# Projection stage of an attention and ternary-MLP block: from a loop over groups to one pipeline of 96 slots

## The diff under test

The loop over groups and slots becomes one loop over 96 slots and a tail, on every engine. What a slot hands on is taken up one slot or more later: rows of slot u are read by DVE in u+1, rounded by ACT in u+2, their low part is made by DVE in u+3 and stored in u+4. Chunk n starts in slot 15n//8, whatever its group: parts in u, sum in u+1, mean in u+3, DVE's six steps in u+4, widened in u+6. Statistics, roots, normalisation, transposes and splits of the next group start 10 to 2 slots ahead. ACT instead of DVE normalises (an Identity with scale and bias) and unloads V; V's bias is added by one more matmul per V tile. The weights come as one V part and four q/k parts, and the first slots need the V part alone. The chunk buffers are four instead of three; half a group of ternary weights is stored at a time. The diff is cut, and of the old loops nothing is repeated:

```diff
@@ -134,14 +134,38 @@
 def project(nc, K, S, x, w_qkv, b_qk, b_v, rope, w_mlp):
     cols = QPG * G
...
     SLOTS = TPG + QKT
+    CHUNKS = NG * QPG
     PJ = 4
     EB = 4
...
+    WB = 4
+    HALVES = 2
+    KPH = QPG // HALVES
+    BROWS = 33
+    BIAS = 16 * DMA
+    LAST = NG * SLOTS + 5
+    STATS, MEAN, ROOT, APPLY, TURN, HIGH, LOW = 10, 9, 7, 5, 3, 2, 2
+    assert KT * 3 * D == 2 * cols
+    chunk_at = {15 * n // 8: n for n in range(CHUNKS)}
+    def started(u):
+        return None if u < 0 else chunk_at.get(u)
+    def tile_of(u):
+        return (u // SLOTS, u % SLOTS) if 0 <= u < NG * SLOTS else (None, None)
+    def rows_of(u):
+        g, s = tile_of(u)
+        return (g, s - TPG) if g is not None and s >= TPG else (None, None)
+    def next_group(u, lead):
+        g, s = divmod(u + lead, SLOTS)
+        return g if s == 0 and 0 < g < NG else None
     ctx = ExitStack()
     with ctx:
...
+            load_x(0)
+            w = w_qkv.rearrange("p (k n) -> p k n", k=KT)
+            sp.dma_start(v_drawn, w[:, :, 2 * D:3 * D]).then_inc(wv_loaded, DMA)
+            for k in range(KT):
+                sp.dma_start(drawn(k), w[:, k, 0:2 * D]).then_inc(wqk_loaded[k], DMA)
+            sp.dma_start(bv[:, :], b_v.broadcast_to([BROWS, D])).then_inc(bv_loaded, DMA)
+            load_rope(0)
...
+            for u in range(LAST + 5):
+                g, s = u // SLOTS, u % SLOTS
+                if s == 1 and 2 <= g + 1 < NG:
+                    load_weights(g + 1)
+                    load_rope(g + 1)
+                if s == 4 and g + 2 < NG:
+                    load_x(g + 2)
+                gv, t = tile_of(u - 2)
+                if gv is not None and t < TPG:
+                    sp.wait_ge(v_read, TPG * gv + t + 1)
+                    sp.dma_start(S["v"][TPG * gv + t], vt[t][:, :]).then_inc(v_stored[t], DMA)
+                if s == 3 and g < NG:
+                    sp.wait_ge(xlo_ready, TPG * (g + 1))
+                    sp.dma_start(S["xn"][g, 0], x_hi[g % 2][:, :, :].bitcast(F32)).then_inc(xn_stored[g % 2], DMA)
+                    sp.dma_start(S["xn"][g, 1], x_lo[g % 2][:, :, :].bitcast(F32)).then_inc(xn_stored[g % 2], DMA)
+                ge, e = rows_of(u - 4)
+                if ge is not None and e % 2:
+                    store_rows(ge, e - 1)
+                    store_rows(ge, e)
+                n = started(u - 8)
+                if n is not None and n % KPH == KPH - 1:
+                    i = n // KPH
+                    sp.wait_ge(wqo_ready, n + 1)
+                    half = slice(i % HALVES * KPH * G, (i % HALVES + 1) * KPH * G)
+                    sp.dma_start(S["wt"][i // HALVES][:, half], wqo[:, half].bitcast(F32)).then_inc(wqo_stored[i % HALVES], DMA)
...
+                elif step == 4:
+                    if g >= 1:
+                        dve.wait_ge(xn_ready, 2 * g)
+                    own.later(dve.reciprocal(rstd[:, :], r4[:, :]))
                 else:
...
+                    dve.scalar_tensor_tensor(out=nmr[:, :], in0=mv[:, :, 0], scalar=-1.0, in1=rstd[:, :],
+                                             op0=ALU.mult, op1=ALU.mult).then_inc(rstd_ready, 1)
...
+            dve.wait_ge(w_hi_ready, 1)
+            dve.tensor_tensor(w_lo[:, :, 2 * D:3 * D], v_drawn, w_hi[:, :, 2 * D:3 * D].bitcast(F32),
+                              ALU.subtract).then_inc(w_split, 1)
+            dve.wait_ge(bvr_set, 2)
+            dve.wait_ge(bvh_ready, 1)
+            dve.tensor_tensor(bvr[HD:BROWS, :], bv[HD:BROWS, :], bvh[HD:BROWS, :].bitcast(F32),
+                              ALU.subtract).then_inc(bvr_ready, 1)
             for t in range(2):
                 x_low(0, t)
...
+            for k in range(KT):
+                dve.wait_ge(w_hi_ready, k + 2)
+                for ab in range(2):
+                    last = dve.tensor_tensor(kept(w_lo, k, ab), halves(k, ab), kept(w_hi, k, ab).bitcast(F32),
+                                             ALU.subtract)
+                last.then_inc(w_split, 1)
+            dve.wait_ge(bias_loaded, BIAS)
+            for u in range(LAST + 4):
+                g, s = tile_of(u)
+                gr, e = rows_of(u - 1)
+                gl, f = rows_of(u - 3)
+                n = started(u - 4)
+                lows = gl is not None and f % 2
+                stats_g, mean_g = next_group(u, STATS), next_group(u, MEAN)
+                root_g, root_h = next_group(u, ROOT), next_group(u, ROOT - 1)
+                low_g = next_group(u, LOW)
+                if n is not None:
+                    ternary(n, 0)
+                if s in (0, 1):
+                    x_low(g, s + 2)
+                if lows:
+                    low(gl, f - 1)
+                if n is not None:
+                    ternary(n, 1)
+                if gr is not None:
+                    straight(gr, e)
+                if n is not None:
+                    ternary(n, 2)
+                if root_g is not None:
+                    norm_root(root_g, 0)
+                if root_h is not None:
+                    norm_root(root_h, 3)
+                if gr is not None:
+                    crossed(gr, e)
+                if n is not None:
+                    ternary(n, 3)
+                if mean_g is not None:
+                    norm_mean(mean_g)
+                if root_g is not None:
+                    norm_root(root_g, 1)
+                if root_h is not None:
+                    norm_root(root_h, 4)
+                if gr is not None and e % 2:
+                    turned(gr, e - 1)
+                if n is not None:
+                    ternary(n, 4)
+                if stats_g is not None:
+                    norm_stats(stats_g)
+                if root_g is not None:
+                    norm_root(root_g, 2)
+                if root_h is not None:
+                    norm_root(root_h, 5)
+                if gr is not None and e % 2:
+                    turned(gr, e)
+                if n is not None:
+                    ternary(n, 5)
+                if low_g is not None:
                     for t in range(2):
...
+                        x_low(low_g, t)
+                if lows:
+                    low(gl, f)
...
+            def norm_apply(g, half):
+                b = g % 2
+                act.wait_ge(rstd_ready, g + 1)
+                for t in (2 * half, 2 * half + 1):
+                    last = act.activation(xg[b][:, t, :], xg[b][:, t, :], ACT.Identity, bias=nmr[:, t:t + 1],
+                                          scale=rstd[:, t:t + 1])
+                last.then_inc(xn_ready, 1)
+            def unload_v(g, t):
+                act.wait_ge(v_ready, TPG * g + t + 1)
+                if g >= 1:
+                    act.wait_ge(v_stored[t], g * DMA)
+                act.activation(vt[t][:, :], pj[(SLOTS * g + t) % PJ][:, :], ACT.Copy).then_inc(v_read, 1)
...
+            def chunk_parts(n):
+                g, k, j = n // QPG, n % QPG, n % WB
+                if k == 0:
+                    act.wait_ge(wq_loaded[g % 2], (g // 2 + 1) * DMA)
+                if n >= WB:
+                    act.wait_ge(wo_ready, n - WB + 1)
+                src = wq[g % 2][:, k * G:(k + 1) * G]
+                act.activation(wb[j][:, :], src, ACT.Copy)
+                act.activation(wg[j][:, :], src, ACT.Sign)
+                act.activation(wa[j][:, :], src, ACT.Abs).then_inc(wa_ready, 1)
+            def chunk_mean(n):
+                act.wait_ge(qsum_ready, n + 1)
+                if n >= 2:
+                    act.wait_ge(wo_ready, n - 1)
+                act.activation(wm[n % 2][:, :], qs[n % 2][:, :], ACT.Copy, scale=1.0 / QGROUP).then_inc(wm_ready, 1)
+            def widen(n):
+                g, k = n // QPG, n % QPG
+                if k % KPH == 0 and g >= 1:
+                    act.wait_ge(wqo_stored[k // KPH], g * DMA)
+                act.wait_ge(wo_ready, n + 1)
+                act.activation(wqo[:, k * G:(k + 1) * G], wo[n % WB][:, :], ACT.Copy).then_inc(wqo_ready, 1)
...
             act.wait_ge(var_ready, 1)
             act.activation(sd[:, :], ve[:, :], ACT.Sqrt).then_inc(sd_ready, 1)
...
+            act.wait_ge(wv_loaded, DMA)
+            act.activation(w_hi[:, :, 2 * D:3 * D], v_drawn, ACT.Copy).then_inc(w_hi_ready, 1)
+            for half in range(2):
+                norm_apply(0, half)
+            act.wait_ge(bv_loaded, DMA)
+            act.activation(bvh[:, :], bv[:, :], ACT.Copy).then_inc(bvh_ready, 1)
+            act.wait_ge(bvr_set, 2)
+            act.activation(bvr[0:1, :], bv[0:1, :], ACT.Copy).then_inc(bvr_ready, 1)
             for t in range(2):
                 x_high(0, t)
...
+            for k in range(KT):
+                act.wait_ge(wqk_loaded[k], DMA)
+                for ab in range(2):
+                    last = act.activation(kept(w_hi, k, ab), halves(k, ab), ACT.Copy)
+                last.then_inc(w_hi_ready, 1)
+            for u in range(LAST + 4):
+                g, s = tile_of(u)
```

(245 more changed lines are left out.)

64 lines of the change are left out of this document (2 added, 62 removed).

## The computation

```python
xn = _layernorm(x)                                   # x: 1 x 4096 x 512, f32
# attention, 16 heads of 32
qkv = jnp.einsum('bsd,ed->bse', xn, w_qkv) + b_qkv
q, k, v = split(qkv)                                 # per head
q = q * cos + _rotate_half(q) * sin
k = k * cos + _rotate_half(k) * sin
out = softmax(causal(q @ k.T / sqrt(32))) @ v
# MLP, on the same xn
def ternary_quant(w_fp32, g=64):
    w = w_fp32.astype(jnp.bfloat16)
    w_g = w.reshape(-1, g)
    scale = jnp.clip(jnp.mean(jnp.abs(w_g), axis=-1, keepdims=True), 1e-08, None)
    q = jnp.clip(jnp.round(w_g / scale), -1, 1)
    w_hat = (q * scale).reshape(w.shape)
    return w + jax.lax.stop_gradient(w_hat - w)
gate, up = split(einsum('bsd,hd->bsh', xn, ternary_quant(w_gate_up)))   # w_gate_up: 4096 x 512
mlp = einsum('bsh,dh->bsd', rms_norm(silu(gate) * up), ternary_quant(w_proj))
result = x + out + mlp
```

## The kernel as it stood

| quantity | value |
|---|---|
| time, median of 3 runs | 3355.68 us |
| the profiled execution's own time | 3352.88 us |
| its span in the profile | 3350.5 us |
| PE busy in the span | 3123.9 us (93%) |
| DVE, ACT, POOL busy | 2042.0, 1707.3, 1778.1 us |
| mean granted TensorE clock | 0.969 |
| PE, tenths busy in 40 slices | 5777769999999959999999999999999999999998 |
| PE clock in the same slices | 9888889999999968999999999999999999999999 |
| DMA in the same slices | 5646554111111171124034044043142241240400 |

### Its profile

One profiled execution on the slowest core, in us unless ns is written; L12 is line 12 of the kernel. 1 busy time (PEld: TensorE's weight loads), 2 busy tenths in 40 slices (PEclk: granted clock), 3 DMA queues, 4 the chain that ended last, 5 costly groups with the idle time before them and its releaser, 6 DMA issues.

```text
span 3350.5 us, 62440 instructions
## 1 busy us (share of the span) xinstructions
PE 3123.9 (93%) x24304; PEld 2199.7 (66%) x24304; DVE 2042.0 (61%) x4172; ACT 1707.3 (51%) x3438; POOL 1778.1 (53%) x1064
## 2 busy tenths in 40 slices
PE   5777769999999959999999999999999999999998
PEld 4655548888888846666666666666666666666665
DVE  6787853333333327666666666766666666666662
ACT  3434433333333305666666665666666665666665
POOL 0000002222222206777778688677777777786886
PEclk9888889999999968999999999999999999999999
DMA  5646554111111171124034044043142241240400
GB/s 191 237 188 231 198 233 145 47 48 49 47 48 49 35 111 18 23 36 58 13 47 58 2 58 52 8 58 39 21 58 29 30 58 20 39 58 2 58 8 8
DMA packets 249186, 227.19 MB, mean 68 GB/s; under 512 B 206176, under 2 KB 206176, under 8 KB 238176
## 3 DMA queue, kind: packets, MB, share of 16 engines
q1 hardware_dynamic: 248928, 223.65, 29.9%
HBM read 135.53 MB, written 88.08 MB: 67 GB/s over the span
## 4 chain that ended last, share of the span: by engine, by line
PE 55%; DVE 5%; ACT 2%; issue 1%; DMA 1%; SPq 0%; DVEq 0%
PE mx L995 15%; PE st L1019 15%; PE pv L1033 13%; DVE pmax L1192 4%; PE misc L1056 3%; PE misc L1062 2%; PE misc L1070 1%; PE misc L1006 1%; ACT p L1147 1%; PE misc L1052 1%; PE misc L1045 1%; PE st L1022 1%; PE mx L998 1%; DVE yh L1219 1%; PE misc L1079 1%
## 5 line engine op out<-in xcount | busy, mean ns | idle before, releaser
L1192 DVE TENSOR_REDUCE pmax<-mx 128x1 f32<-128x512 f32 (+3 forms) x2304 | 1355.9, 638 | 678.2 <-PE mx L995 544.2
L1147 ACT ACTIVATE p<-st 128x512 f32<-128x512 f32 (+3 forms) x2304 | 1142.5, 584 | 771.9 <-PE st L1019 609.3
L1253 POOL TENSOR_TENSOR acc<-acc,p 128x1024 f32<-128x1024 f32 x544 | 1293.7, 2378 | 71.7 <-POOL acc L1253 31.0
L995 PE MATMUL mx<-kst,qst 96*128 96x512 f32 (+3 forms) x2304 | 941.5, 413 | 53.2 <-DMA vh<-v_tokens 35.5
L1019 PE MATMUL st<-qst,kst 98*128 98x512 f32 (+3 forms) x2304 | 942.6, 411 | 8.7 <-ACT p L1147 7.0
L1019 PEld LDWEIGHTS st<-qst,kst 98*128 98x128 f32 x2304 | 437.2, 190 | 302.2 <-issue 184.4
L995 PEld LDWEIGHTS mx<-kst,qst 96*128 96x128 f32 x2304 | 442.5, 192 | 211.4 <-DVE pmax L1192 127.0
L1033 PE MATMUL pv<-p,vh 128*32 128x512 f32 x3584 | 439.6, 600 | 0.9 <-ACT p L1147 0.8
L720 PE MATMUL gu<-m_x_hi,wt 128*128 128x512 f32 x1024 | 399.5, 390 | 23.5 <-DMA wt<-w_ternary 23.5
L721 PE MATMUL gu<-m_x_lo,wt 128*128 128x512 f32 x1024 | 399.3, 390 | 0.0
L775 POOL COPY sqa<-sq 128x512 f32<-128x512 f32 x8 | 4.9, 612 | 733.0 <-ACT sq L761 733.0
(11 more groups left out here) (111 smaller groups left out, 3696.9 us busy)
## 6 DMA issues: line engine op xcount, KB each, us to landing
qst<-qk_split SPq DMA_DIRECT2D x96, 256.0 KB, 12.2
kst<-qk_split SPq DMA_DIRECT2D x96, 256.0 KB, 17.5
qk_split<-e_hi SPq DMA_DIRECT2D x64, 256.0 KB, 2.0
qk_split<-e_lo SPq DMA_DIRECT2D x64, 256.0 KB, 2.3
wq<-w_mlp SPq DMA_DIRECT2D x8, 1536.0 KB, 10.0
w_ternary<-wqo SPq DMA_DIRECT2D x8, 1536.0 KB, 6.8
wt<-w_ternary SPq DMA_DIRECT2D x7, 1536.0 KB, 23.8
m_x_hi<-xn_split SPq DMA_DIRECT2D x9, 1024.0 KB, 4.8
```

The costliest lines, as they stand in the source:

```text
L995: last = pe.matmul(mx[p % BANKS][:, 0:w], qst[b][0:ROWS, q], kst[b][0:ROWS, kc * G:kc * G + w], start=True, stop=kc < g)
L1147: act.activation(pt[n % RING][:, j, w], st[(TPG * n + j) % BANKS][:, w], ACT.Exp, scale=SCALE).then_inc(p_ready, 1)
L1192: dve.reduce_max(pmax[k % 2][:, t, kc:kc + 1], mx[p % BANKS][:, 0:w], axis=AX.X).then_inc(mx_read, 1)
L1253: own.step(pool.tensor_tensor(out, a, b, ALU.add))
```

## Forecast, written ahead of the run

VectorE was to limit the projection at 330 us, TensorE close behind at 303 us, with stalls making 355 us. From 3355.7 us, 93 us for the slots and 5 us for the start left 3258 us, 8 in 10 between 3235 and 3295 us.

## Timing with the edit

Run time went down by 2.9%.

The kernel takes 3258.2 us (median of 4 runs, 3255.49 to 3261.42) against 3355.75 us before (3355.55 to 3357.89): ratio 0.9708, 95% interval 0.9691 to 0.9725. The profiled execution spans 3256.3 us.

The account below looks back on a forecast made before the run.

Parts of the forecast that it names:

- TensorE's long waits vanish and the busiest engine is what remains: Projection: with hand-overs a slot or more apart, 99 us of TensorE's waits nearly vanish, leaving the busiest engine's time.
- VectorE becomes the limit, at 330 us of work, TensorE close behind: Projection: VectorE, at 41 us a group and 330 us in all, sets the limit; TensorE is close behind, ScalarE below.
- TensorE needs 303 us at full clock: Projection: 1360 TensorE instructions, the 32 bias matmuls included, at 0.22 us each at full clock make 303 us.
- 96 slots in 355 us, 93 us gained: Projection: the 96 slots take 355 us, 3.7 us each, against 448 us before, a gain of 93 us.
- The start gives 5 us, the drain nothing: Around the projection: starting with V's weights alone saves some 5 us; drain, ternary weight load and later stages stay unchanged.
- Work moved off VectorE: Projection, 50 to 500 us: without unloading V and normalising, 21.9 and 15.3 us, VectorE's 347.7 us become about 313 us.
- The strongest way to a slower kernel, half clock through short gaps in every slot: Projection: short TensorE gaps keep its clock at half, 606 us instead of 448 us, about 3510 us total; slower: chance 0.03.

## Looking back

### Why the prediction was right

3258 us were predicted, 3258.2 us measured. The main cause is the spacing of the hand-overs: with TensorE's waits in the projection down from 99 to 24 us, its clock rose from 0.88 to 0.96, and the MLP behind it began 100 us earlier. With all of the change kept but the moved work given back to VectorE, 83 of these 100 us remained (3275.0 us, ratio 0.9739 against 0.9708), and 52 us of them are traced to the spacing of two chains.

- **TensorE's long waits vanish and the busiest engine is what remains.** Right in the main: three quarters of them went. The waits for a chunk's magnitudes fell from 31.2 to 2.8 us, for normalised x (without the start) from 29.9 to 1.0 us, and for the low part of x from 37.7 to 19.7 us; this last one still comes at every group's start, up to 4.5 us long, while VectorE works without a break. Two chains were tested apart. With the chunks' steps as close together as before, the kernel took 3293.0 us (ratio 0.9800) and its MLP began 33 us later; with the next group's statistics to splits as late as before, 3276.6 us (0.9744) and 19 us later. They sum to 52 of the 83 us, or by the medians' ratios to 43 of 88 us, if the two add up. Of the rest 9 us are the early start with V's weights. What the others belong to (the slot put between TensorE's q and k rows and VectorE, whose waits for them fell from 23.6 to 8.4 us; the placing of chunks across groups, the fourth buffer, the order within slots, the half stores) was not tried one by one.
- **VectorE becomes the limit, at 330 us of work, TensorE close behind.** Right: VectorE is busy for 327 us between TensorE's first and last instruction of the stage, and for 96% of the time from 50 to 350 us. One 0.42 us step less per chunk, 20 us of VectorE's time, let the MLP begin 18.6 us earlier, while 26 us less of matmuls in the V tiles brought 7.8 us. ScalarE, which took the work on, stayed below as forecast, 222.5 of 353 us.
- **TensorE needs 303 us at full clock.** Too low: 329.6 us busy at a clock of 0.96 are 316 us. About half of the miss is the 32 bias matmuls: the forecast counted them at the mean of 0.22 us each, 7 us, and the rows give 14 us (302 us of busy time times clock without them, 316 us with them; 0.43 us from the start of one to the next matmul's). The other half is the rate: it came from the stretch from 50 to 500 us at a mean clock of 0.86, which also counts the clock while TensorE idles; that this is the reason is argued, not shown. It didn't hurt, as VectorE was above it either way.
- **96 slots in 355 us, 93 us gained.** From TensorE's first instruction in the stage to its last it is 353.2 us, 89.3 us less than before: the length after was right within 2 us, the 448 us taken for the length before were 442.5 us.
- **The start gives 5 us, the drain nothing.** The start gave 7.8 us and the load of the ternary weights 3.4 us: 6 us more than forecast. The stages behind, taken as unchanged, came out 6.3 us longer in the profiled runs. Nothing was changed in them, and in the old loop with only the work moved they were longer still, by 11 us, so the record doesn't tie this to the pipeline; part of it is that the profiled execution of the kernel before was 2.8 us faster than that kernel's median. So 4 us less were gained in the stage than forecast, 6 us more around it, and some 3 us were lost behind it: that the sum met the median within 1 us is luck, that it came within 10 us is not.
- **Work moved off VectorE.** The forecast took some 35 us off its load and let all of it count. In the pipeline it was worth 17 us (10 us by the medians), since 12 us of VectorE's time were idle and took up the work. In the old loop the same move alone made the kernel slower, 3389.7 us (ratio 1.0086), and the MLP began 30 us later. ScalarE waited 43.5 us for the factors and 14.9 us for V tiles, and VectorE's wait for a chunk's mean grew from 45 to 98 us, so the relief was lost; and TensorE had more to do, some 14 us of bias matmuls.
- **The strongest way to a slower kernel, half clock through short gaps in every slot.** It did not come. TensorE's waits got fewer, and its mean clock rose to 0.96. Where one remained, the clock fell: behind a wait of 2.5 us near a group's start some 7 us were at 0.50.

### What to carry to other kernels

In this stage no engine was full, and the waits were a few microseconds each, on every engine, at every tile group: the limit was how close the hand-overs stood. In such a case put the consumer a slot or more behind the producer in every engine's program before moving work between engines. Moving work to a less busy engine in a tightly coupled loop can cost time: here its new waits stood ahead of other work in ScalarE's program, and the extra matmuls that came with it took about half of what was lost. To say which of two nearly full engines sets the pace, take a little work off each in turn; busy shares of 93% and 96% did not tell that a microsecond of the one was worth 0.3 us and of the other 0.9 us. Where a profile is one execution, hold its shift against the ratio of the medians: here they differed by up to 7 us.

### What was not expected of the hardware

- Relieving a loaded engine did not pay by itself: with 37 us of VectorE operations given to ScalarE, the unpipelined kernel took 29 us more. TensorE idled only 6 us more in the stage, but was busy for 363.8 instead of 343.3 us, some 14 us of it for the 32 bias matmuls and some 6 us at a lower clock (0.87 against 0.88).
- Bias matmuls of 33 rows cost more than the mean matmul: 0.43 us from the start of one to the next matmul's at full clock, where the forecast had 0.22 us.
- The clock returned time on top of the waits that were removed: 75.6 us less waiting came with 13.7 us less busy time, in spite of the 32 matmuls added. Behind one wait of 2.5 us some 7 us were at half clock, an estimated 3.5 us lost besides the wait.
